# Another bank for the third transposition of probabilities, a split first gate chunk and another order of drains in a fused attention and feed-forward kernel

## The chip, the cores and the metric

The kernel runs on one core of a Trainium2 chip. The metric is the device time of one execution in microseconds (us). One execution was also taken by the hardware profiler, and all rows below are from it.

## The reference

The input x has 32 × 64 = 2048 tokens of 256 channels, and each batch of 64 tokens has a context of 64 positions with 64 channels. The block is a cross attention of 16 heads followed by a gated feed-forward network, each with a layer norm before it and a residual around it:

```
h   = layernorm(x)
q   = rope(einsum(h @ Wq.T, w_kc_q)); q_r = q @ W_qr     (per head)
kv  = rope(ctx);                      k_r = kv @ W_kr     (per head)
p   = softmax(q_r @ k_r.T);           c = p @ kv
x1  = x + (c @ w_kc_kv.T, heads side by side) @ Wo.T
h2  = layernorm(x1)
out = x1 + down(silu(gate(h2)) * up(h2))     (704 hidden channels, int weights with scales)
```

## The kernel before, in words

Products of weights are folded once at the start (`fold_a`, `fold_m`, `fold_n`), so that a tile needs a query product (a_w), a latent product (m_w), scores against the rotated context, and one projection of the context (n_w). Operands that must be precise are kept as a high half (rounded) and a low half (the rest); `THREE` lists the products high × high, high × low and low × high. Here the weights of the feed-forward network have no low half, and the code with `whole` leaves their low product out.

The 2048 tokens are eight tiles of 256. In step t the engines work on three tiles at once: the queries of tile t, the attention of tile u = t − 1 and the feed-forward network of tile v = t − 2. The queries are 12 units (n = 0 to 11, `q_unit`, line 1129): TensorE writes a unit to one of two banks, VectorE multiplies it with the rotation tables (`rope`, lines 831 and 832, its read counted by q_read), GpSimd adds the two parts (L447). After each three units comes a latent product (`to_latent`, L1167), whose result ScalarE copies (L534). Between the units the order of the other work is written out by hand for each engine: `body` is one step, `last` the work that is left after the eighth step. Each engine follows its own list and waits on semaphores.

The work of tile u: `scores` (L1198) in two halves, their maxima on VectorE (L860), the exponentials on ScalarE (L551, in the tail L563 and L569), the sums' inverses on VectorE (L879), the division on GpSimd (L453), four transpositions `turn_probs` (L1212), each copied to SBUF by ScalarE (`copy_prob_t`, L575), two products with the context `attend` (L1225), four context chunks split into halves (L580, L883), and two projections `project` (L1234).

The work of tile v: six chunks `gate_up` (L1260), each with 128 gate and 128 up columns (the sixth has half of that); ScalarE takes the tanh (L593); VectorE makes the product in two steps, `gate` (L919, L922, counted by gate_done); ScalarE rounds it to the high half (`high_hidden`, L599), GpSimd forms the low half (L462), and `down` (L1275) multiplies all with the last weights. x2, the normed x1, is turned by TensorE (`turn_x2`, L1242), copied by ScalarE (x2t_hi, L585) and its low half formed by VectorE (x2t_ready, L911). `begin_y` (L665) copies x1 to the output buffer.

PSUM has eight banks. Two hold query units (q_ps), one the latent product (lat_ps), and five (bank[0] to bank[4]) go round among everything else. The lists f_bank (gate chunks), s_bank (scores), p_bank (transposed probabilities), c_bank (context) and the others say which use gets which; lists with `_last` replace them for the last two tiles. An instruction that writes a bank waits until the last reader of what was in it is done. So the third transposition, in bank[3], waits for the product of gate chunk 4, in the same bank:

```
f_bank = [bank[0], bank[1], bank[1], bank[2], bank[3], bank[0]]
p_bank = [bank[1], bank[4], bank[3], bank[4]]
```

## Time and profile before

| | us |
|---|---|
| median of 3 runs | 423.9 |
| lowest and highest | 422.42, 424.57 |
| profiled execution, its own time | 423.44 |
| its span in the profile | 421.6 |
| TensorE busy in the span | 394.4 |

The profiled time counts the whole execution; the span runs from the first to the last instruction that the profiler shows. Busy time of TensorE (PE) is that of its matmuls; its weight loads (PEld) overlap them. Matmuls are pipelined: in the timeline the duration of a group runs a little into the next one, so the step from one start to the next is the cost of a group. Rows of the timeline show start, duration, engine, line, operation, tiles and, in brackets, how long the engine had stood idle and what ended that.

### The profile page before, as it was taken

How to read it: one execution, taken by the hardware profiler on the slowest of the kernel's cores; microseconds unless marked ns; L12 is line 12 of the kernel's file. 1: busy time of each engine (PE TensorE's matmuls, PEld its weight loads, DVE VectorE, ACT ScalarE, POOL GpSimd, SP SyncE). 2: the span in 40 equal slices, each digit the busy share in tenths (PEclk: the TensorE clock that was granted, in tenths of full speed). 3: DMA queues.
4: the chain of work that ended last, by engine and by line, in shares of the span. 5: the costliest groups of instructions: out<-in, count | busy, mean ns of one | idle time of the engine just before them, and what ended most of it. 6: DMA issues, size and time to landing. Idle time of an engine off the chain costs nothing.

```text
span 421.6 us, 12270 instructions
## 1 busy us (share of the span) xinstructions
PE 394.4 (94%) x4549; PEld 348.3 (83%) x4549; DVE 297.2 (70%) x661; ACT 205.8 (49%) x781; POOL 223.0 (53%) x224
## 2 busy tenths in 40 slices
PE   7999979899999999999999999999999999996985
PEld 6888767797879898898979988898979887975784
DVE  3569946586868876687768777687678686767554
ACT  3249629403862259413951267423950376328514
POOL 1259637343773458535763568335853578343324
PEclk9999989999999999999999999999999999999799
DMA  8995031102100031002200130002200110011000
GB/s 290 334 290 173 17 77 46 36 20 59 49 26 20 24 108 29 25 25 72 59 25 19 37 87 25 25 25 81 56 25 22 44 57 23 22 39 38 2 27 28
DMA packets 34111, 26.21 MB, mean 62 GB/s; under 512 B 12064, under 2 KB 33440, under 8 KB 34080
## 3 DMA queue, kind: packets, MB, share of 16 engines
q1 hardware_dynamic: 27936, 20.47, 16.7%
q10 hardware_dynamic: 6144, 5.32, 4.4%
q8 instruction: 21, 0.34, 0.4%
q14 instruction: 10, 0.08, 0.1%
HBM read 15.28 MB, written 2.10 MB: 41 GB/s over the span
## 4 chain that ended last, share of the span: by engine, by line
PE 57%; ACT 22%; DVE 12%; issue 6%; POOL 2%; SPq 1%; DMA 0%; POOLq 0%; ACTq 0%; DVEq 0%
PE banks L1144 18%; ACT prob L551 16%; PE banks L1234 10%; PE banks L1167 8%; PE banks L1260 4%; PE banks L1275 4%; PE banks L1225 4%; PE banks L1212 2%; DVE rowmax L860 2%; PE banks L1086 2%; DVE tanh_g L919 2%; ACT tanh_g L593 2%; DVE qsin L832 2%; DVE tanh_g L922 2%; PE banks L1385 1%
## 5 line engine op out<-in xcount | busy, mean ns | idle before, releaser
L1144 PE MATMUL banks<-xt,a_w 128*128 128x256 f32 x1152 | 159.8, 288 | 2.6 <-DVE a_w L941 1.6
L1144 PEld LDWEIGHTS banks<-xt,a_w 128*128 128x128 f32 x1152 | 143.6, 190 | 8.8 <-issue 3.6
L447 POOL TENSOR_TENSOR q_long<-q_long,qsin 128x512 f32<-128x512 f32 x64 | 83.2, 1300 | 105.3 <-DVE qsin L832 105.3
L551 ACT ACTIVATE prob<-banks,rowmax 128x64 f32<-128x64 f32 x224 | 69.1, 408 | 9.2 <-DVE rowmax L860 9.2
L534 ACT ACTIVATE latent<-banks 128x512 f32<-128x512 f32 (+1 forms) x39 | 20.4, 544 | 96.4 <-PE banks L1167 96.4
L832 DVE TENSOR_TENSOR qsin<-banks,ropeq 128x512 f32<-128x512 f32 x96 | 65.3, 680 | 0.0
L831 DVE TENSOR_TENSOR q_long<-banks,ropeq 128x512 f32<-128x512 f32 x64 | 43.8, 685 | 26.2 <-PE banks L1144 25.3
L551 ACT ACTIVATION_READ_ACCUMULATOR prob<-banks,rowmax 128x1 f32 x224 | 61.1, 302 | 0.0
L447 POOL TENSOR_TENSOR q_mixed<-q_mixed,qsin 128x512 f32<-128x512 f32 x32 | 41.0, 1281 | 30.5 <-DVE qsin L832 30.3
L1260 PE MATMUL banks<-x2t,gu_w 128*128 128x256 f32 x352 | 52.2, 292 | 3.4 <-DVE x2t L911 2.0
L1260 PEld LDWEIGHTS banks<-x2t,gu_w 128*128 128x128 f32 x352 | 45.0, 191 | 10.2 <-issue 5.0
L1234 PEld LDWEIGHTS banks<-n_w,ctx_t 128*128 128x128 f32 x384 | 46.4, 188 | 3.1 <-DVE ctx_t L883 2.7
L1234 PE MATMUL banks<-n_w,ctx_t 128*128 128x256 f32 x384 | 48.7, 283 | 0.0
L453 POOL TENSOR_TENSOR prob<-prob,rinv 128x512 f32<-128x512 f32 x32 | 33.3, 1044 | 5.1 <-DVE rinv L879 5.1
L883 DVE TENSOR_TENSOR ctx_t<-banks,ctx_t 128x512 fp32r<-128x512 f32 x32 | 21.2, 685 | 20.5 <-ACT ctx_t L580 20.5
L462 POOL TENSOR_TENSOR hid<-tanh_g,hid 128x256 fp32r<-128x256 f32 x40 | 29.3, 732 | 9.6 <-ACT hid L599 9.6
L593 ACT ACTIVATE tanh_g<-banks,half_gate 128x256 f32<-128x256 f32 (+1 forms) x48 | 25.4, 530 | 18.0 <-PE banks L1260 18.0
L1167 PE MATMUL banks<-q_long,m_w 64*64 64x256 f32 x512 | 34.0, 380 | 0.0
L919 DVE SCALAR_TENSOR_TENSOR tanh_g<-tanh_g,banks 128x256 f32<-128x256 f32 (+1 forms) x48 | 20.0, 416 | 18.4 <-ACT tanh_g L593 18.4
L599 ACT ACTIVATE hid<-tanh_g 128x256 fp32r<-128x256 f32 (+1 forms) x48 | 22.2, 463 | 21.7 <-DVE tanh_g L922 21.4
L831 DVE TENSOR_TENSOR q_mixed<-banks,ropeq 128x512 f32<-128x512 f32 x32 | 22.1, 689 | 10.2 <-PE banks L1144 9.6
L1212 PE MATMUL banks<-ident,prob 128*128 128x128 f32 x128 | 20.6, 288 | 8.9 <-DVE tanh_g L922 5.7
(94 smaller groups left out, 533.3 us busy)
## 6 DMA issues: line engine op xcount, KB each, us to landing
q_short<-q_mixed SPq DMA_DIRECT2D x256, 32.0 KB, 1.9
xn<-in_x SPq DMA_DIRECT2D x8, 256.0 KB, 3.0
wq_in<-in_wq SPq DMA_DIRECT2D x8, 256.0 KB, 6.7
wq_in<-in_wo_t ACTq DMA_DIRECT2D x4, 512.0 KB, 5.2
xres<-in_x SPq DMA_DIRECT2D x8, 256.0 KB, 2.6
out_y<-y SPq DMA_DIRECT2D x16, 128.0 KB, 1.7
wkcq_in<-in_w_kc_q SPq DMA_DIRECT2D x8, 192.0 KB, 6.5
gu_in<-in_gate_up_t ACTq DMA_DIRECT2D x2, 704.0 KB, 7.8
```

The lines of the kernel that those rows point to most:

```text
L447: pool.tensor_tensor(q, q, qsin[:, n % 2, :], ALU.add).then_inc(q_summed, 1)
L453: pool.tensor_tensor(e, e, r, ALU.mult).then_inc(prob_ready, 1)
L462: pool.tensor_tensor(hid[:, LO, j, :], tanh_g[:, j % 3, :], hid[:, HI, j, :].bitcast(F32), ALU.subtract).then_inc(hid_ready, 1)
L551: last = act.activation(prob[:, b, cols], s_bank[2 * (b // 2) + g % 2][:, at:at + S], ACT.Exp, bias=rowmax[:, b, g:g + 1], accum_out=rowsu ...
L593: act.activation(tanh_g[0:rows, j % 3, :], of_tile(f_bank, f_last, u, j)[0:rows, 0:TILE], ACT.Tanh, scale=half_gate[0:rows, j:j + 1]).then ...
L831: dve.tensor_tensor(by_position(rotated(n)), q, table(0), ALU.mult)
L832: dve.tensor_tensor(by_position(qsin[:, n % 2, :].rearrange("p (c n) -> p c n", c=2)), q[:, ::-1], table(1), ALU.mult).then_inc(q_read, 1)
L1144: mm = pe.matmul(q_ps[n % 2][:, half * TILE:(half + 1) * TILE], a_w[:, ws, k, g, kind, half, :], xt[:, xs, k, :], start=(i == 0), stop=(i ...
L1167: mm = pe.matmul(lat_banks(t, g, (e,))[DC * p:DC * p + DC, 0, :], m_w[rows, c, 2 * g + p, :], q, start=(c == 2), stop=(c == 1))
L1212: mm = pe.transpose(of_tile(p_bank, p_last, u, b)[:, cols], prob[:, b, cols], ident[:])
L1234: mm = pe.matmul(of_tile(o_bank, o_last, u, s)[:, 0:DIM], ctx_t[:, xs, s, p, :], n_w[:, ws, p, :], start=(i == 0), stop=(i == len(steps) - 1))
L1260: mm = pe.matmul(ps[:, col:col + TILE], gu_w[:, ws, k, at:at + P], x2t[:, xs, k, :], start=(i == 0), stop=(i == len(steps) - 1))
```

## The change

Bank lists: the third transposition goes to bank[1] (behind the copy of the first) and the context chunks 1 and 3 change places. `attend(u, s)` waits for gate chunk 4 (s = 0) or 5 (s = 1). Lists of the last two tiles change too. `gate_up(v, 0)` starts on the high half of x2 in the steps, and meets the wait for the low half before its last two products of the gate part. VectorE makes gate 1 after the first maxima, and gate 4 and 5 both after rotation 6. ScalarE makes the first exponentials before the copy of hidden 1, and the sixth tanh before the copy of hidden 4. `last` has another order on TensorE, ScalarE and VectorE.

```diff
@@ -169,19 +169,19 @@
         fold_banks = [by_bank[:, 3:5], by_bank[:, 6:8]]
         f_bank = [bank[0], bank[1], bank[1], bank[2], bank[3], bank[0]]
         s_bank = [bank[2], bank[3], bank[4], bank[0]]
-        p_bank = [bank[1], bank[4], bank[3], bank[4]]
-        c_bank = [bank[2], bank[1], bank[0], bank[3]]
+        p_bank = [bank[1], bank[4], bank[1], bank[4]]
+        c_bank = [bank[2], bank[3], bank[0], bank[1]]
         o_bank = [bank[2], bank[4]]
         d_bank = [bank[0], bank[4]]
         x2_bank, x_bank, kv_bank = [bank[1]], bank[2], bank[3]
 
-        f_last = {NT - 2: [q_ps[0], q_ps[1], bank[1], lat_ps, bank[1], q_ps[1]],
-                  NT - 1: [bank[3], bank[1], lat_ps, bank[4], bank[0], q_ps[0]]}
+        f_last = {NT - 2: [q_ps[0], bank[1], lat_ps, bank[1], lat_ps, bank[1]],
+                  NT - 1: [bank[2], bank[3], bank[1], bank[4], bank[0], lat_ps]}
         p_last = {NT - 1: [bank[2], bank[3], bank[4], bank[0]]}
         c_last = {NT - 1: [q_ps[1], q_ps[0], bank[2], bank[3]]}
         o_last = {NT - 1: [bank[4], bank[0]]}
-        d_last = {NT - 2: [q_ps[0], q_ps[1]], NT - 1: [q_ps[1], bank[2]]}
-        x2_last = {NT - 1: [bank[2]]}
+        d_last = {NT - 2: [q_ps[1], q_ps[0]], NT - 1: [bank[2], bank[3]]}
+        x2_last = {NT - 1: [lat_ps]}
 
         def of_tile(banks, last_banks, tile, n=0):
 
@@ -683,8 +683,8 @@
                     if n == 3 and attention:
                         exp(u, 1)
                     if n == 6 and ending:
+                        tanh(v, 5)
                         high_hidden(v, 4)
-                        tanh(v, 5)
                     if n in (4, 7, 10) and not (n == 4 and attention or peeled(t, 0)):
                         copy_latent(t, n // QC - 1)
                     if n == 7 and attention:
@@ -692,10 +692,12 @@
                         copy_ctx(u, 0)
                         copy_prob_t(u, 3)
                         copy_ctx(u, 1)
-                    if 1 <= n <= 2 and ending:
-                        high_hidden(v, n - 1)
+                    if n == 1 and ending:
+                        high_hidden(v, 0)
                     if n == 2 and attention:
                         exp(u, 0)
+                    if n == 2 and ending:
+                        high_hidden(v, 1)
                     if 4 <= n <= 5 and ending:
                         high_hidden(v, n - 2)
                     if n == 0 and ending:
@@ -746,29 +748,29 @@
                 copy_latent(u, GROUPS - 1)
                 tanh(v, 0)
                 high_hidden(v, 0)
+                for s in range(SUBS):
+                    begin_y(v, s)
                 exp_even(u, 0)
                 exp_shifted(0)
                 tanh(v, 1)
                 exp_even(u, 1)
+                exp_shifted(1)
                 copy_prob_t(u, 0)
+                copy_prob_t(u, 1)
                 high_hidden(v, 1)
                 tanh(v, 2)
-                exp_shifted(1)
+                copy_ctx(u, 0)
+                copy_prob_t(u, 2)
+                copy_ctx(u, 1)
+                copy_prob_t(u, 3)
+                high_hidden(v, 2)
                 tanh(v, 3)
-                copy_prob_t(u, 1)
-                high_hidden(v, 2)
+                copy_ctx(u, 2)
+                copy_ctx(u, 3)
                 tanh(v, 4)
-                copy_ctx(u, 0)
-                copy_ctx(u, 1)
-                copy_prob_t(u, 2)
                 high_hidden(v, 3)
-                copy_prob_t(u, 3)
                 tanh(v, 5)
                 high_hidden(v, 4)
-                for s in range(SUBS):
-                    begin_y(v, s)
-                copy_ctx(u, 2)
-                copy_ctx(u, 3)
                 high_hidden(v, 5)
                 copy_x2t(u)
                 for j in range(HC):
@@ -977,11 +979,13 @@
                     if n == 11 and more:
                         split_xt(t + 1)
                     rope(t, n)
-                    if n < 2 and ending:
-                        gate(v, n)
+                    if n == 0 and ending:
+                        gate(v, 0)
                     if 1 <= n <= 2 and attention:
                         maxima(u, 2 * n - 2)
                         maxima(u, 2 * n - 1)
+                    if n == 1 and ending:
+                        gate(v, 1)
                     if 2 <= n <= 3 and attention:
                         inverses(u, n - 2)
                     if n == 3 and ending:
@@ -990,8 +994,11 @@
                         inverses(u, 2)
                     if n == 5 and attention:
                         inverses(u, 3)
-                    if 4 <= n <= 6 and ending:
-                        gate(v, n - 1)
+                    if n == 4 and ending:
+                        gate(v, 3)
+                    if n == 6 and ending:
+                        gate(v, 4)
+                        gate(v, 5)
                     if n == 7 and attention:
                         split_ctx(u, 0)
                         split_ctx(u, 1)
@@ -1033,26 +1040,27 @@
                 shift(u, 0)
                 maxima(u, 2)
                 maxima(u, 3)
+                shift(u, 1)
                 sums(u, 0)
                 inverses(u, 0)
                 inverses(u, 1)
-                shift(u, 1)
                 gate(v, 1)
-                gate(v, 2)
                 sums(u, 1)
                 inverses(u, 2)
                 inverses(u, 3)
-                gate(v, 3)
-                gate(v, 4)
+                gate(v, 2)
                 split_ctx(u, 0)
                 split_ctx(u, 1)
-                gate(v, 5)
+                gate(v, 3)
                 split_ctx(u, 2)
                 split_ctx(u, 3)
+                gate(v, 4)
+                residual(u, 0, True)
+                gate(v, 5)
+                norm2(u, 0)
+                residual(u, 1, True)
                 low_rest(v)
-                for s in range(SUBS):
-                    residual(u, s, True)
-                    norm2(u, s)
+                norm2(u, 1)
                 scale_down(v, 0)
                 split_x2t(u)
                 scale_down(v, 1)
@@ -1205,8 +1213,8 @@
                     pe.wait_ge(gate_done, HC * (u - 1) + 3)
                 if b == 1 and not last:
                     pe.wait_ge(exp_done, TB * u + 4)
-                if b == 2 and ending and not last:
-                    pe.wait_ge(gate_done, HC * (u - 1) + 5)
+                if b == 2 and not last:
+                    pe.wait_ge(prob_t_ready, TB * u + 1)
                 for i in range(BLK):
                     cols = slice(i * P, (i + 1) * P)
                     mm = pe.transpose(of_tile(p_bank, p_last, u, b)[:, cols], prob[:, b, cols], ident[:])
@@ -1216,7 +1224,7 @@
 
                 pe.wait_ge(prob_t_ready, TB * u + 2 * s + 2)
                 if ending and not last:
-                    pe.wait_ge(gate_done, HC * (u - 1) + 4 + 2 * s)
+                    pe.wait_ge(gate_done, HC * (u - 1) + 5 + s)
                 pe.sem_inc(attend_begun, 1)
                 for b in (2 * s, 2 * s + 1):
                     for quarter in range(2):
@@ -1245,8 +1253,10 @@
 
             def gate_up(v, j, whole, last=False):
 
-                if j == 0:
+                if j == 0 and last:
                     pe.wait_ge(x2t_ready, v + 1)
+                if j == 0 and not last:
+                    pe.wait_ge(x2t_hi, v + 1)
                 if j == 2 and not last:
                     pe.wait_ge(gate_done, HC * v + 2)
                 if j == 3 and not last:
@@ -1256,7 +1266,12 @@
                 parts = [(j * P, 0)] if j == HFULL else [(j * P, 0), (HID + HREST + j * P, TILE)]
                 for at, col in parts:
                     steps = [(k, ws, xs) for k in range(KX) for ws, xs in THREE if not (whole and ws == LO)]
+                    low_behind = j == 0 and col == 0 and not last
+                    if low_behind:
+                        steps.sort(key=lambda step: step[2] == LO)
                     for i, (k, ws, xs) in enumerate(steps):
+                        if low_behind and i == len(steps) - KX:
+                            pe.wait_ge(x2t_ready, v + 1)
                         mm = pe.matmul(ps[:, col:col + TILE], gu_w[:, ws, k, at:at + P], x2t[:, xs, k, :],
                                        start=(i == 0), stop=(i == len(steps) - 1))
                 mm.then_inc(gu_done, 1)
@@ -1345,31 +1360,32 @@
                 to_latent(u, GROUPS - 1)
                 gate_up(v, 0, whole, last=True)
                 scores(u, 0, True)
+                scores(u, 1, True)
                 gate_up(v, 1, whole, last=True)
-                scores(u, 1, True)
+                pe.wait_ge(lat_ready, GROUPS * NT)
                 gate_up(v, 2, whole, last=True)
-                gate_up(v, 3, whole, last=True)
                 turn_probs(u, 0, True, last=True)
                 turn_probs(u, 1, True, last=True)
-                pe.wait_ge(gate_done, HC * v + 3)
-                gate_up(v, 4, whole, last=True)
+                pe.wait_ge(gate_done, HC * v + 2)
+                gate_up(v, 3, whole, last=True)
                 attend(u, 0, True, last=True)
                 turn_probs(u, 2, True, last=True)
                 turn_probs(u, 3, True, last=True)
-                pe.wait_ge(ctx_ready, TB * u + 1)
-                gate_up(v, 5, whole, last=True)
+                pe.wait_ge(gate_done, HC * v + 3)
+                gate_up(v, 4, whole, last=True)
                 attend(u, 1, True, last=True)
                 project(u, 0)
+                pe.wait_ge(gate_done, HC * v + 4)
+                gate_up(v, 5, whole, last=True)
                 project(u, 1)
-                down(v, 0, whole)
+                for s in range(SUBS):
+                    down(v, s, whole, range(HC - 1))
                 turn_x2(u, 0)
-                down(v, 1, whole)
+                for s in range(SUBS):
+                    down(v, s, whole, range(HC - 1, HC))
                 turn_x2(u, 1)
                 for j in range(HC):
-                    if j == HC - 1:
-                        pe.wait_ge(y_ready, SUBS * v + 1)
                     gate_up(u, j, whole, last=True)
-                pe.wait_ge(y_ready, SUBS * v + 2)
                 for chunks in (range(HC - 1), range(HC - 1, HC)):
                     for s in range(SUBS):
                         down(u, s, whole, chunks)
```

## Rows read from the trace of the kernel before

**Rows 1.** The page: busy us of each engine; the chain of waits by line.

```profile
PE 394.4 (94%) x4549; PEld 348.3 (83%) x4549; DVE 297.2 (70%) x661; ACT 205.8 (49%) x781; POOL 223.0 (53%) x224
...
PE banks L1144 18%; ACT prob L551 16%; PE banks L1234 10%; PE banks L1167 8%; PE banks L1260 4%; PE banks L1275 4%; PE banks L1225 4%; PE banks L1212 2%; DVE rowmax L860 2%; PE banks L1086 2%; DVE tanh_g L919 2%; ACT tanh_g L593 2%; DVE qsin L832 2%; DVE tanh_g L922 2%; PE banks L1385 1%
```

**Rows 2.** Waits of TensorE: line, awaited work, us in total, times, longest.

```profile
PE banks L1212 <- DVE tanh_g L922: 5.7, 6, 1.0
...
PE banks L1260 <- DVE x2t L911: 2.0, 2, 1.4
```

**Rows 3.** Timeline of units 6 and 7 in one tile (start, us, ...).

```profile
210.39 1.66 PE L1144 MATMUL banks<-xt,a_w 128*128 128x256 f32 x12
...
211.39 0.81 ACT L575 ACTIVATE prob_t<-banks 128x512 f32<-128x512 f32 x1
...
212.24 0.72 PE L1260 MATMUL banks<-x2t,gu_w 128*128 128x256 f32 x4
...
213.36 0.48 DVE L922 SCALAR_TENSOR_TENSOR tanh_g<-tanh_g,scale_h,banks 128x256 f32<-128x256 f32 x1
...
213.75 0.68 DVE L831 TENSOR_TENSOR q_mixed<-banks,ropeq 128x512 f32<-128x512 f32 x1
...
213.89 0.66 PE L1212 MATMUL banks<-ident,prob 128*128 128x128 f32 x4 [0.93 <-DVE tanh_g L922]
...
217.24 1.04 PE L1225 MATMUL banks<-prob_t,kv_bd 64*64 64x256 f32 x16
```

**Rows 4.** Timeline: units 11 to 3 of the same tile, and the next tile's chunk 0.

```profile
190.35 1.65 PE L1144 MATMUL banks<-xt,a_w 128*128 128x256 f32 x12
...
192.01 1.21 PE L1260 MATMUL banks<-x2t,gu_w 128*128 128x256 f32 x8
...
199.32 1.28 DVE L860 TENSOR_REDUCE rowmax<-banks 128x8 f32<-128x512 f32 x2
199.43 0.42 ACT L599 ACTIVATE hid<-tanh_g 128x256 fp32r<-128x256 f32 x1 [2.79 <-DVE tanh_g L922]
...
200.96 1.69 PE L1144 MATMUL banks<-xt,a_w 128*128 128x256 f32 x12
...
202.49 1.11 PE L1260 MATMUL banks<-x2t,gu_w 128*128 128x256 f32 x8
...
238.47 1.22 PE L1260 MATMUL banks<-x2t,gu_w 128*128 128x256 f32 x8
```

**Rows 5.** Timeline of the tail.

```profile
380.60 0.48 DVE L922 SCALAR_TENSOR_TENSOR tanh_g<-tanh_g,scale_h,banks 128x256 f32<-128x256 f32 x1
...
381.72 0.31 ACT L563 ACTIVATE prob<-banks,rowmax 128x64 f32<-128x64 f32 x1 [0.18 <-DVE rowmax L860]
...
382.85 2.17 PE L1260 MATMUL banks<-x2t,gu_w 128*128 128x256 f32 x16
...
386.85 0.66 PE L1212 MATMUL banks<-ident,prob 128*128 128x128 f32 x4 [1.83 <-POOL prob L453]
...
389.83 2.07 PE L1260 MATMUL banks<-x2t,gu_w 128*128 128x256 f32 x8 [1.33 <-DVE tanh_g L922]
...
390.69 2.04 POOL L453 TENSOR_TENSOR prob<-prob,rinv 128x512 f32<-128x512 f32 x2 [1.44 <-DVE rinv L879]
...
391.83 1.99 PE L1225 MATMUL banks<-prob_t,kv_bd 64*64 64x256 f32 x16
...
396.84 0.71 ACT L665 ACTIVATE y<-x 128x256 f32<-128x256 f32 x2
...
397.46 5.94 PE L1234 MATMUL banks<-n_w,ctx_t 128*128 128x256 f32 x48
...
406.09 0.38 PE L1242 MATMUL banks<-ident,x2n 128*128 128x128 f32 x2
```

**Rows 6.** Two stretches of the tail: busy us (instructions) by engine, then TensorE's granted clock.

```profile
388.00:389.00 1.00, 0.50 (x4) 0.26 (x3) 0.16 (x1) 1.00 (x4) 0.48 (x1) 0.69 0.00 0
394.00:395.00 1.00, 1.00 (x6) 1.00 (x6) 0.49 (x1) 1.00 (x3) 0.00 (x0) 0.50 0.00 0
```

## The prediction

> **What bounds the kernel now.** I read the page's busy shares first. TensorE is busy 394.4 of 421.6 us, 94%; VectorE, ScalarE and GpSimd stay at 70%, 49% and 53% [rows 1]. TensorE is the resource, so a change can win only its idle time, time at a low clock, and the cost of single steps.
>
> I then read the list of waits for the idle time. Its largest entry is the transposition of probabilities (L1212) held by the gate product of VectorE (L922): 5.7 us, 6 times, never over 1.0 [rows 2]. The kernel is in its steady pattern for six tiles (t = 2 to 7), so this is one stall of about 0.95 us in each. A period is 46.46 us (gate chunk 0 starts at 192.01 and again at 238.47) [rows 4].
>
> The timeline of one tile shows the stall [rows 3]. The third transposition, `turn_probs(u, 2)`, starts at 213.89 after 0.93 us idle. It writes bank 3, which still holds gate chunk 4, and that chunk is read until the product L922 ends at 213.36 + 0.48 = 213.84. TensorE was through with chunk 5 at 212.24 + 0.72 = 212.96. The product is late because chunk 4's tanh comes behind ScalarE's exponentials; these are 16% of the chain of waits, the second largest share [rows 1].
>
> **The change, part by part.**
>
> *A. Bank of the third transposition.* It now goes to bank 1, with a wait for the first copy of probabilities, `copy_prob_t(u, 0)`. That copy ends at 211.39 + 0.81 = 212.20 [rows 3]; TensorE comes at 212.96. The margin is 0.76 us, so no wait should take the place of the old one. Behind the new wait stand, on TensorE, unit 7, the latent product and the rest of the tile. The context chunk that now ends in bank 1 is split before the second half of the projection starts, and x2 is turned into that bank only later, so nothing new waits there. The wait on gate chunk 4 moves to `attend(u, 0)`, at 217.24 [rows 3]; with TensorE 0.93 earlier that is 216.3. Removed: 6 × 0.93 = 5.6 us. Ends: 0 (the copy slips as far as the gate product was late) and 5.7.
>
> *B. Gate chunks 4 and 5 behind rotation 6.* The rotation began at 213.75, behind gate 4; its input is there when unit 6 ends, at 210.39 + 1.66 = 212.05 [rows 3]. It can start 1.7 us earlier, which keeps the next latent product, which waits for its read, from becoming the next stall. Gate 4 runs after the rotation's two steps (2 × 0.68 us from 212.05) and its own two (0.48 each, the row of L922) and ends near 214.4. That is 1.9 us ahead of its one urgent reader, `attend(u, 0)` at 216.3. Gate 5 ends 1 us after it, ahead of the second attend. Cost 0; without that cover it would be the excess, once per tile.
>
> *C. Maxima before gate 1, exponentials before the copy of hidden 1.* The maxima start at 199.32, behind the two steps of gate 1 [rows 4]. They move some 0.8 us forward, and `exp(u, 0)` no longer waits for the copy L599 at 199.43. Part of this is given back where ScalarE waits for the latent product of unit 4, so I expect `copy_prob_t(u, 0)` 0 to 0.8 us earlier, which adds to the margin of A. Moved back: gate 1 by the 1.28 us of the maxima, to about 200.7. TensorE's chunk 2 needs it at 202.49 [rows 4]: cover 1.8 us. The copy of hidden 1 and GpSimd's low half of it move back some 3 us; the exponentials don't wait for them. 0 on the path; what passes the cover of chunk 2 would be lost per tile.
>
> *D. Gate chunk 0 split.* It starts on the high half alone (x2t_hi) and meets x2t_ready behind two products of its first part. TensorE waited twice for the low half, 2.0 us in all, the longer one 1.4 in the tail [rows 2]; so the other, in the first of the six tiles, is 0.6. Two of the eight products that take 1.21 us cover 0.3 of it; I take 0.25. In the other five, unit 11 takes 192.01 − 190.35 = 1.66 us to its successor, and a unit with no such neighbour 202.49 − 200.96 = 1.53 [rows 4]; I take 0.1 each. Together 0.75. Ends: −0.3 (a loss, by estimate half of that 0.1 for each of six added waits) and 1.1.
>
> *E. The tail.* Up to the end of chunk 0 nothing changes. `scores(u, 1)` now comes directly behind `scores(u, 0)` and waits for gate 0, which ends at 380.60 + 0.48 = 381.08 [rows 5]; it ends near 382.2. Chunks 1 and 2 end at 384.4. On ScalarE `begin_y` twice (0.71 us) now stands ahead of the exponentials that began at 381.72: they begin some 0.53 later. The first transposition moves from 386.85 to 387.4, the second to 388.4 [rows 5]. From 384.4 to 388.8 TensorE has only these two (0.66 each). Before, it was as empty from 382.85 + 2.17 = 385.02 to 389.83. So I expect the same fall of the granted clock: 0.69 in 388 to 389, then 0.50, the lower level (1.2 GHz), up to 395 [rows 6].
>
> From there I gain. Chunk 3 needs gate 1 only, which is done by 387.4: it starts at 388.8, where the next chunk waited until 389.83. `attend(u, 0)` follows at 389.9 at the full clock and 390.8 at half (a chunk takes 1.21 or 2.07), against 391.83. GpSimd's probabilities for the third and fourth transposition hardly move (they end at 391.7 and 392.7), so these end at 393.2 or 394.3. Chunk 4 ends at 394.3 or 395.4, the second attend a us later. Half of the projection (5.94 for both halves), chunk 5 (0.6) and the other half follow without a gap: end 401.8 or 402.9, against 403.4. Twenty products of the down stage (0.124 each, as in the projection: 5.94 over 48), a turn and two more put the last x2 turn at 404.8 or 405.9, against 406.09 [rows 5]. Behind it stands the same chain of chunks on the other engines. Gain 1.3 or 0.2; I take 0.8, between them. Ends: −2.6 (the third rival) and 1.7, if the late exponentials cost nothing.
>
> **Sum**, on the profiled execution's 423.44 us (span 421.6): 5.6 + 0.75 + 0.8 = 7.15, so 416.3. The median of the runs shown, 423.9, is 0.46 above the profiled time; I take **416.4**, near the profiled one.
>
> The Trainium skill ("TensorE: Matmul & The Clock Gate", Part 1: The HAM clock gate) says that the throttled level is the default and that activity releases it. The trace agrees: 0.50 after the near-empty stretch, full again behind gapless work. By that rule a gap that the new order leaves in the tail would cost twice, as idle time and as a low clock behind it. The third and the last of the rivals are this, as mechanisms of this kernel and priced from rows.
>
> **The rivals.**
>
> *1. The stall is replaced in part.* ScalarE's copy becomes the wait. For: ScalarE's share of the chain of waits; the margin is only 0.76 us. Against: C moves the copy forward. If it ended 1.2 us later (213.4), 0.48 would be won per tile, 2.9 in all: 423.44 − 2.9 − 0.75 − 0.8 = 419.0. 10%.
>
> *2. The stall is replaced in full*, by the copy or another wait of that chain, so that the change doesn't do what it says: 423.44 − 1.55 = 421.9, no change. Against: the list of waits has nothing else of that size in these tiles. 4%.
>
> *3. The loop wins, the tail loses.* The clock stays half until the first half of the projection is through. Its 2.97 us take 1.7 times as long (2.07 over 1.21), 2.1 us more, and the late exponentials add 0.5: tail +2.6, 423.44 − 6.35 + 2.6 = 419.7. Against: the empty stretch is no longer than before. 10%.
>
> *4. Slower.* The clock stays half from 388 to the end. Place: TensorE's work after 397.46. Price at the ratio 1.7 less one: 0.7 × 5.94 = 4.2 for the projection, 0.7 × 2.7 = 1.9 for the 22 products of the first down stage, for the last tile's six chunks 2.07 instead of the 0.96 that VectorE spends on each (twice 0.48), 6.6, and 1.9 for the last down stage: 14.6. With 6.35 won before it, 423.44 − 6.35 + 14.6 = 431.7. It decides once the loss passes 6.35, that is, once the low clock outlasts the projection and the first down stage (6.1). For: gaps remain in TensorE's work. Against: it rose by itself before 397 with gaps of the same kind. 4%.
>
> **How the numbers follow.** The forecast has 72%, with its own range 414.4 to 418.2 (A 5.2 to 5.7, D −0.1 to 1.1, the tail 0 to 1.7, and about 1 us for the spread of runs). Rivals 1 and 3 reach to 419.7. I give 414.4 to 419.2. About 0.5%, 2.1 us, is what a measurement of this kernel can tell from no change. Faster by more: the forecast and rivals 1 and 3, less 2% for cases at the edge, 0.90. Within: rival 2 and that edge, 0.06. Slower: rival 4, 0.04.
>
> **What would show it.** A: no idle time before L1212 put down to L922, the third transposition directly behind chunk 5, and a period near 45.4 us. B: rotation 6 right behind unit 6, `attend(u, 0)` without idle time. C: the maxima ahead of gate 1 and the first exponential some 0.8 us earlier after unit 1. D: chunk 0 of the first such tile idle for 0.35 us or less. E: the last x2 turn 0.2 to 1.3 us earlier when counted from chunk 0 of the last stage, with a spell of half clock of about the old length. Wrong would be a new row of TensorE waiting for L575 of several us, a period over 46 us, or half clock beyond the projection.

## The result, and the profile after

The changed kernel takes 412.9 us in the median of 4 runs (412.11 to 414.94), beside 423.16 for the kernel before. The ratio is 0.9745 with a 95% interval of 0.9709 to 0.9782: some 10.3 us faster. I had predicted 416.4, 7.5 us faster, with a range from 414.4; the direction was right, the size too small, and the time lies below the range. Measured again later it took 413.78 (6 runs, ratio 0.9769, 0.9731 to 0.9807), still below.

The page of the changed kernel, its span and the busy line that answers to [rows 1]:

```profile
span 411.6 us, 12270 instructions
...
PE 388.8 (94%) x4549; PEld 345.9 (84%) x4549; DVE 295.9 (72%) x661; ACT 205.7 (50%) x781; POOL 223.1 (54%) x224
```

TensorE's share is 94% as before, of a shorter span: its busy time fell by 5.6 us as well, so what went is not only time that the page counts as idle. The list of TensorE's waits (line, awaited work, us in total, times, longest), where lines have moved down by 2 to 16 (L1220 is the transposition, L1275 the gate chunk, L924 the gate product's second step):

```profile
PE banks L1220 <- POOL prob L453: 3.0, 2, 2.7
...
PE banks L1275 <- DVE x2t L913: 1.8, 2, 1.4
PE banks L1220 <- ACT prob L551: 0.9, 1, 0.9
...
PE banks L1206 <- DVE tanh_g L924: 0.5, 1, 0.5
```

The row of 5.7 us for the gate product [rows 2] is gone, and no new wait for ScalarE's copies of the probabilities (L575) has come. The longest row, for GpSimd's division, belongs to the tail. The same units of the same tile as in [rows 3], in the timeline (start, us, engine, line, ...):

```profile
206.55 0.67 ACT L575 ACTIVATE prob_t<-banks 128x512 f32<-128x512 f32 x1
...
207.40 0.73 PE L1275 MATMUL banks<-x2t,gu_w 128*128 128x256 f32 x4
207.42 0.69 DVE L833 TENSOR_TENSOR q_mixed<-banks,ropeq 128x512 f32<-128x512 f32 x1 [0.45 <-PE banks L1152]
...
207.97 0.60 PE L1220 MATMUL banks<-ident,prob 128*128 128x128 f32 x4
...
208.32 1.67 PE L1152 MATMUL banks<-xt,a_w 128*128 128x256 f32 x12
...
209.07 0.48 DVE L924 SCALAR_TENSOR_TENSOR tanh_g<-tanh_g,scale_h,banks 128x256 f32<-128x256 f32 x1
...
209.92 0.66 PE L1175 MATMUL banks<-q_short,m_w 64*64 64x256 f32 x8
...
211.26 1.04 PE L1233 MATMUL banks<-prob_t,kv_bd 64*64 64x256 f32 x16
```

The third transposition starts at 207.97, right behind chunk 5 (207.40) and with no idle time in brackets. The copy that it waits for ended at 206.55 + 0.67 = 207.22. Rotation 6 (L833) starts at 207.42, before the gate products, and the product of chunk 4 ends at 209.55, ahead of `attend(u, 0)` at 211.26.

I measure the period from the latent product at the start of one step to that of the next. In the changed kernel these start at 143.65 and 188.52: 44.87 us. In the kernel before it was 46.47. Both are also the means of the five periods from t = 2 to the step t = 7; the periods below are such means. Where the 10.0 us between the two spans (421.6 and 411.6) went, by starts of the same work in the two traces:

| stretch | before, us | after, us | difference |
|---|---|---|---|
| start to the first of these latent products (t = 2) | 100.21 | 98.79 | −1.42 |
| six tiles, to the latent product of the tail | 276.73 | 267.28 | −9.45 |
| tail, to the last x2 turn | 29.15 | 27.95 | −1.20 |
| last x2 turn to the last group of the down stage | 9.55 | 9.67 | +0.12 |
| from there to the end of the span | 5.96 | 7.91 | +1.95 |

The prediction had 6.35 for the loop and 0.8 for the tail. The loop gave half as much again.

### The profile page after: what moved, and what is told of

The parts are those of the page before. It is cut to its first block, busy times and chain, and to the rows that moved or that the text cites. A ratio compares the mean times of both kernels' runs of the same rounds, so it can differ in the third digit from the quotient of the medians.

```text
span 411.6 us, 12270 instructions
## 1 busy us (share of the span) xinstructions
PE 388.8 (94%) x4549; PEld 345.9 (84%) x4549; DVE 295.9 (72%) x661; ACT 205.7 (50%) x781; POOL 223.1 (54%) x224
## 4 chain that ended last, share of the span: by engine, by line
PE 81%; DVE 6%; ACT 3%; issue 3%; DMA 2%; POOL 2%; SPq 1%; POOLq 0%; ACTq 0%; DVEq 0%
PE banks L1152 30%; PE banks L1242 11%; PE banks L1175 10%; PE banks L1275 10%; PE banks L1290 4%; PE banks L1233 4%; PE banks L1206 4%; PE banks L1220 4%; PE banks L1094 2%; DMA wkcq_in<-in_w_kc_q 1%; SPq L384 1%; DVE kvs L844 1%; ACT prob L551 1%; DVE tanh_g L924 1%; DVE qsin L834 1%
## 5 line engine op out<-in xcount | busy, mean ns | idle before, releaser
L1152 PE MATMUL banks<-xt,a_w 128*128 128x256 f32 x1152 | 158.2, 286 | 3.0 <-DVE a_w L943 2.1
L551 ACT ACTIVATE prob<-banks,rowmax 128x64 f32<-128x64 f32 x224 | 67.6, 355 | 22.4 <-DVE rowmax L862 22.4
L534 ACT ACTIVATE latent<-banks 128x512 f32<-128x512 f32 (+1 forms) x39 | 19.5, 520 | 87.2 <-PE banks L1175 86.8
L833 DVE TENSOR_TENSOR q_long<-banks,ropeq 128x512 f32<-128x512 f32 x64 | 43.9, 686 | 24.4 <-PE banks L1152 24.0
L447 POOL TENSOR_TENSOR q_mixed<-q_mixed,qsin 128x512 f32<-128x512 f32 x32 | 41.0, 1281 | 27.8 <-DVE qsin L834 27.6
L551 ACT ACTIVATION_READ_ACCUMULATOR prob<-banks,rowmax 128x1 f32 x224 | 55.5, 250 | 0.0
L1275 PE MATMUL banks<-x2t,gu_w 128*128 128x256 f32 x352 | 52.0, 291 | 1.8 <-DVE x2t L913 1.8
L1275 PEld LDWEIGHTS banks<-x2t,gu_w 128*128 128x128 f32 x352 | 45.4, 191 | 7.3 <-issue 5.0
L593 ACT ACTIVATE tanh_g<-banks,half_gate 128x256 f32<-128x256 f32 (+1 forms) x48 | 23.9, 498 | 16.9 <-PE banks L1275 16.9
L833 DVE TENSOR_TENSOR q_mixed<-banks,ropeq 128x512 f32<-128x512 f32 x32 | 21.8, 681 | 12.4 <-PE banks L1152 12.1
L1175 PEld LDWEIGHTS banks<-q_long,m_w 64*64 64x64 f32 x512 | 20.0, 133 | 7.6
L1290 PE MATMUL banks<-down_w,hid 128*128 128x256 f32 x176 | 25.4, 290 | 0.9 <-POOL hid L462 0.9
```

The lines of the kernel that those rows point to most:

```text
L447: pool.tensor_tensor(q, q, qsin[:, n % 2, :], ALU.add).then_inc(q_summed, 1)
L551: last = act.activation(prob[:, b, cols], s_bank[2 * (b // 2) + g % 2][:, at:at + S], ACT.Exp, bias=rowmax[:, b, g:g + 1], accum_out=rowsu ...
L593: act.activation(tanh_g[0:rows, j % 3, :], of_tile(f_bank, f_last, u, j)[0:rows, 0:TILE], ACT.Tanh, scale=half_gate[0:rows, j:j + 1]).then ...
L833: dve.tensor_tensor(by_position(rotated(n)), q, table(0), ALU.mult)
L1152: mm = pe.matmul(q_ps[n % 2][:, half * TILE:(half + 1) * TILE], a_w[:, ws, k, g, kind, half, :], xt[:, xs, k, :], start=(i == 0), stop=(i ...
L1175: mm = pe.matmul(lat_banks(t, g, (e,))[DC * p:DC * p + DC, 0, :], m_w[rows, c, 2 * g + p, :], q, start=(c == 2), stop=(c == 1))
```

## The experiments

I first looked for the missing 3 us step by step, from start to start. Two theories: that of the prediction (the idle times in brackets are the stalls, and edits without one cost nothing), and that of the steps (a step from start to start is longer than its own work wherever the next weight load couldn't go ahead, whether or not TensorE's list shows a wait; its figures were read from the trace of the changed kernel). Periods below are read as above, from latent product to latent product; the kernel before has 46.47, the changed one 44.87. Times are medians, with the ratio to the kernel before, measured beside them.

**The bank alone** (`bank_only`).

```diff
-        p_bank = [bank[1], bank[4], bank[3], bank[4]]
-        c_bank = [bank[2], bank[1], bank[0], bank[3]]
+        p_bank = [bank[1], bank[4], bank[1], bank[4]]
+        c_bank = [bank[2], bank[3], bank[0], bank[1]]
-                if b == 2 and ending and not last:
-                    pe.wait_ge(gate_done, HC * (u - 1) + 5)
+                if b == 2 and not last:
+                    pe.wait_ge(prob_t_ready, TB * u + 1)
-                    pe.wait_ge(gate_done, HC * (u - 1) + 4 + 2 * s)
+                    pe.wait_ge(gate_done, HC * (u - 1) + 5 + s)
```

> The kernel before with the bank of the third transposition and the two waits that belong to it alone. Theory of the prediction (the stall is what stands in brackets before L1212, 0.93 us a tile): period 45.53 us, time 5.6 us below the kernel before. Theory of the steps (a stall is the step from the start of chunk 5 to the start of the third transposition, 1.65 us before and 0.57 after, and the unit behind it starts 0.07 sooner): period 45.3 us, time 6.9 us below. Rival (rotation 6, still behind gate 4, becomes the next wait, of the latent product): at least 0.1 us of idle time before the latent product in each tile, period 45.5 to 45.8 us.

Measured: 418.26 us, ratio 0.9897 (0.986 to 0.9934); period 45.77. The stall is gone, but the rival came: the list of waits has a new row (the latent product, here L1167, for rotation 6), and the timeline shows why.

```profile
PE banks L1167 <- DVE qsin L832: 2.2, 6, 0.4
```

```profile
164.97 0.48 DVE L922 SCALAR_TENSOR_TENSOR tanh_g<-tanh_g,scale_h,banks 128x256 f32<-128x256 f32 x1
...
165.97 0.68 DVE L832 TENSOR_TENSOR qsin<-banks,ropeq 128x512 f32<-128x512 f32 x1
...
166.80 0.66 PE L1167 MATMUL banks<-q_short,m_w 64*64 64x256 f32 x8 [0.35 <-DVE qsin L832]
```

Gate 4 ends at 164.97 + 0.48, rotation 6 only behind it at 165.97 + 0.68 = 166.65, and the latent product starts at 166.80. So 0.37 us of idle time per tile took the place of the stall.

**Bank and gate order** (`bank_gate`): the edit above and

```diff
-                    if 4 <= n <= 6 and ending:
-                        gate(v, n - 1)
+                    if n == 4 and ending:
+                        gate(v, 3)
+                    if n == 6 and ending:
+                        gate(v, 4)
+                        gate(v, 5)
-                        high_hidden(v, 4)
                         tanh(v, 5)
+                        high_hidden(v, 4)
```

> The kernel before with the new bank of the third transposition and gate chunks 4 and 5 both behind rotation 6, without the other edits. Theory of the prediction: the stall of 0.93 us a tile goes and nothing takes its place, period 45.54 us. Theory of the steps: the step from chunk 5 to the third transposition falls from 1.65 to 0.57 us and the one behind it by 0.07, period 45.32 us; the wait of the latent product for rotation 6 that the bank alone left (0.37 us a tile) is gone. Rival: rotation 6 is not the whole cover, and a wait of the second attend for gate 5 or of the copy of probabilities appears; period above 45.6 us.

Measured: 417.41 us, ratio 0.9838 (0.9783 to 0.9893); period 45.34. That is 1.13 us per tile; over the six tiles, up to the latent product of the tail, it is 6.88 us (276.73 before, 269.85 here), 1.15 each: the value of the steps (1.15) and not of the bracket (0.93). The new wait for rotation 6 is gone.

**Gate order alone** (`gate_only`): only the second of these edits.

> The kernel before with only gate chunks 4 and 5 behind rotation 6 (and the sixth tanh ahead of the copy of hidden 4): the third transposition still waits in bank 3 for the product of chunk 4. Theory of the prediction: that product now ends behind a rotation of 1.36 us, some 0.5 us later, and the stall grows by it: period 46.9 to 47.0 us, 3 us slower than the kernel before. Rival: rotation 6 is earlier, so the latent product has less to wait for, and the two cancel; period 46.4 to 46.5 us.

Measured: 426.37 us, ratio 1.0049 (1.0017 to 1.0081), slower; period 47.02. The stall grew as expected, from 5.7 to

```profile
PE banks L1215 <- DVE tanh_g L922: 8.8, 6, 1.5
```

So the order is a loss of 0.55 us per tile without the bank, and worth 0.43 (45.77 − 45.34) with it.

**The first exponentials' order alone** (`order_only`).

```diff
-                    if n < 2 and ending:
-                        gate(v, n)
+                    if n == 0 and ending:
+                        gate(v, 0)
...
+                    if n == 1 and ending:
+                        gate(v, 1)
-                    if 1 <= n <= 2 and ending:
-                        high_hidden(v, n - 1)
+                    if n == 1 and ending:
+                        high_hidden(v, 0)
                     if n == 2 and attention:
                         exp(u, 0)
+                    if n == 2 and ending:
+                        high_hidden(v, 1)
```

> The kernel before with only the maxima ahead of gate 1 and the first exponentials ahead of the copy of hidden 1. Theory of the prediction: ScalarE's chain is 0 to 0.8 us earlier, nothing else moves on TensorE; the stall before the third transposition shrinks by as much, so a period of 45.7 to 46.46 us. Theory of the steps: besides that, the 0.20 us per tile that the changed kernel saves between chunk 3 and chunk 4 (unit 5 starting sooner behind a latent copy that ScalarE makes sooner) belong to this order: gaps chunk 3 to unit 5 of 1.05 instead of 1.13 us and unit 5 to chunk 4 of 1.40 instead of 1.52 us. Rival: these 0.20 us come from another edit; the two gaps stay at 1.13 and 1.52 us.

Measured: 422.22 us, ratio 0.9967 (0.9943 to 0.999); period 46.13. The stall fell only a little, to

```profile
PE banks L1216 <- DVE tanh_g L924: 4.9, 6, 0.9
```

that is 0.13 us per tile of the 0.34. The other 0.2 is where the theory of the steps had it: chunk 3 to unit 5 takes 1.05 us (158.24 to 159.29), unit 5 to chunk 4 1.41 (160.70).

**The changed kernel without that order** (`no_max`): these lines as in the kernel before, the rest as changed.

> The changed kernel with the maxima and the first exponentials in the order of before. Theory of the prediction: this order costs nothing on TensorE's path, period 44.87 us as in the changed kernel. Theory of the steps: unit 5 waits again for a latent copy that ScalarE makes late, 0.20 us a tile: gaps 1.13 and 1.52 us around unit 5, period 45.07 us, 1.2 us slower than the changed kernel. Rival: without the earlier chain the copy of probabilities also comes later than TensorE, and idle time before the third transposition returns, period above 45.2 us. The tail is the new one: if its last store ends 1.9 us later than in the old tail's traces here too (3.3 instead of 1.4 us of waiting for the store), that belongs to the tail; if it is 1.4, the changed kernel's trace had it by chance.

Measured: 414.43 us, ratio 0.9755 (0.9698 to 0.9812); period 45.11, 0.24 above the changed kernel, with mean gaps of 1.17 and 1.53 around unit 5 (1.05 and 1.41 in the changed kernel) and no idle time before the third transposition. The order is worth 0.21 to 0.25 us per tile in the changed kernel too; its two moves, on VectorE and on ScalarE, were not run apart. What it does shows in the kernel before and after it, at unit 5, which may only start when ScalarE has copied the latent product (L534). First before:

```profile
160.31 0.72 ACT L534 ACTIVATE latent<-banks 128x512 f32<-128x512 f32 x1
...
161.08 1.47 PEld L1144 LDWEIGHTS banks<-xt,a_w 128*128 128x128 f32 x12
161.08 1.68 PE L1144 MATMUL banks<-xt,a_w 128*128 128x256 f32 x12
...
162.60 1.10 PE L1260 MATMUL banks<-x2t,gu_w 128*128 128x256 f32 x8
```

then after:

```profile
157.06 0.60 ACT L534 ACTIVATE latent<-banks 128x512 f32<-128x512 f32 x1
...
157.85 1.48 PEld L1152 LDWEIGHTS banks<-xt,a_w 128*128 128x128 f32 x12
157.97 1.57 PE L1152 MATMUL banks<-xt,a_w 128*128 128x256 f32 x12
...
159.37 1.10 PE L1275 MATMUL banks<-x2t,gu_w 128*128 128x256 f32 x8
```

Before, the copy ends at 161.03, and unit 5's first weight load (PEld) and first matmul start together at 161.08. After, ScalarE is free in time, the copy ends at 157.66, and the weight load goes at 157.85, 0.12 ahead of the matmul. TensorE counts as busy in both, and its list of waits has no row for it. The list for the weight loads (PEld) has a wait of theirs for this copy, but only 0.2 us once in the kernel before; in `low_only`, below, it is 0.9 us in five.

**The split of chunk 0 alone** (`low_only`): the wait for x2t_ready becomes one for x2t_hi, the products with the high half come first, and x2t_ready is waited for before the last two of the gate part.

> The kernel before with only the first gate chunk split at the wait for the low half. Theory of the prediction: 0.1 us per tile and 0.25 in the first, 0.75 us in all, period 46.36 us. Theory of the steps: 0.25 us per tile (unit 11 to chunk 0 1.49 instead of 1.66 us, chunk 0 to the latent product 1.07 instead of 1.15 us), period 46.2 us, time 1.3 to 1.5 us below the kernel before. Rival: TensorE only waits for the same exponentials afterwards, as the stall before the third transposition hangs on a chain that this edit doesn't start sooner: the stall grows by what chunk 0 wins, and the period stays at 46.46 us.

Measured: 421.85 us, ratio 0.9956 (0.9924 to 0.9988); period 46.29. The latent product comes 0.24 us sooner after unit 11, as the steps said, but the period falls by 0.18 only. The rival did not come: the stall stands with 5.7 us as before. Of the difference, 0.03 went into the step ahead of unit 5. First the weight load of chunk 0 in the kernel before and the row of its list of waits, then the changed kernel:

```profile
192.01 1.01 PEld L1260 LDWEIGHTS banks<-x2t,gu_w 128*128 128x128 f32 x8 [0.21 <-DVE x2t L911]
```

```profile
PEld banks L1260 <- DVE x2t L911: 3.5, 7, 1.7
```

```profile
185.95 1.65 PE L1152 MATMUL banks<-xt,a_w 128*128 128x256 f32 x12
...
186.87 0.69 DVE L913 TENSOR_TENSOR x2t<-banks,x2t 128x512 fp32r<-128x512 f32 x1
187.33 1.05 PEld L1275 LDWEIGHTS banks<-x2t,gu_w 128*128 128x128 f32 x8
187.44 1.15 PE L1275 MATMUL banks<-x2t,gu_w 128*128 128x256 f32 x8
...
188.52 0.66 PE L1175 MATMUL banks<-q_short,m_w 64*64 64x256 f32 x8
```

Unit 11 to chunk 0 takes 1.49 us (1.66 before), chunk 0 to the latent product 1.08 (1.15), and the weight load at 187.33 is ahead of the matmul; before, both started at 192.01. The weight loads thus waited seven times for the low half, where [rows 2] has two waits of the matmuls. The low half is ready at 186.87 + 0.69 = 187.56, so with the old wait it would have been this late again.

**The old tail** (`no_tail`), with all edits of the loop: the lists of the last two tiles and the three functions `last` as in the kernel before.

> The changed kernel with the tail (the order behind the eighth step and the banks of the last two tiles) of the kernel before. Theory of the prediction: the new tail is worth 0.8 us, so this is 0.8 us slower than the changed kernel, some 413.7. From the two traces, lat product of the tail to the last down stage 38.70 before and 37.62 after: 1.1 us slower. Rival: the end of the last store, 2 us later in the changed kernel's trace, belongs to the new tail, and this one ends 1 us faster than the changed kernel.

Measured: 413.02 us, ratio 0.9768 (0.9726 to 0.981): no different from the changed kernel in time, though in the trace the last x2 turn comes 29.15 us after the tail's latent product, not 27.95. So I ran both once more, side by side (`after_again`, `no_tail_again`).

> The changed kernel once more, beside the next one, to tell chance from cause where the trace of the changed kernel differs outside the loop: the first latent product of t = 1 at 8.4 to 8.5 us after the one before it (9.81 in the trace of before), and the last store landing after a wait of 3.3 us (1.4 in the trace of before). Theory of chance: either value can come in either kernel. Rival (the new tail makes the store late): the wait is 3.0 us or more again here and 1.5 us or less in the kernel with the old tail.

> The changed kernel with the tail of the kernel before, once more. By the traces up to the last down stage it should be 1.1 us slower than the changed kernel; the first comparison of times had the two alike (413.02 and 412.9). Theory of the prediction: 0.8 to 1.2 us slower. Rival (the new tail gives its gain back in the last store): alike or faster.

Measured: 413.78 us (412.09 to 415.46, 6 runs) for the changed kernel and 414.21 us (413.24 to 415.9, 6 runs) with the old tail. The difference of 0.43 is smaller than the spread of either, so the times don't show what the tail is worth. The traces do up to the last store, as far as the low clock below allows. The store's landing comes in two lengths whatever the kernel: SyncE's wait for the store in the trace of the changed kernel, of the same kernel again, and of the old tail again:

```profile
SPq L421 <- DMA out_y<-y: 3.3, 1, 3.3
```

```profile
SPq L421 <- DMA out_y<-y: 1.5, 1, 1.5
```

```profile
SPq L421 <- DMA out_y<-y: 3.2, 1, 3.2
```

The same kernel has both values, and the old tail now has the long one.

**The tail's output copies later** (`late_y`).

```diff
-                for s in range(SUBS):
-                    begin_y(v, s)
                 exp_even(u, 0)
...
                 tanh(v, 2)
+                for s in range(SUBS):
+                    begin_y(v, s)
                 copy_ctx(u, 0)
```

> The changed kernel with ScalarE's two copies for the output of the tail (0.71 us) behind the third tanh instead of ahead of the exponentials. Theory of the prediction: they put the exponentials off by 0.4 to 0.5 us, and the tail's chain hangs on these: the last x2 turn comes 27.5 instead of 27.95 us after the tail's latent product, time 0.4 us lower. Rival: the tail hangs on gate 1 and the second half of the exponentials through other waits, and the clock falls for as long; the last x2 turn stays at 27.9 us or later.

Measured: 413.59 us (ratio 0.9732, 0.9674 to 0.979); the last x2 turn at 27.67. The copies cost 0.28 us where they stand, less than the 0.4 to 0.5 expected, and not to be seen in the time.

**Chunk 3 into the gap** (`fill_only`, one run) and **with GpSimd's order and the later copies** (`tail_fill`).

```diff
                 gate_up(v, 2, whole, last=True)
+                gate_up(v, 3, whole, last=True)
                 turn_probs(u, 0, True, last=True)
                 turn_probs(u, 1, True, last=True)
                 pe.wait_ge(gate_done, HC * v + 2)
-                gate_up(v, 3, whole, last=True)
```

The banks: chunks 3 and 5 in q_ps[1], the first context chunk and first down product in bank[1], chunk 2 of the last tile in q_ps[1]. `tail_fill` also has the edit of `late_y`, and GpSimd's `probs(u, 2)` and `probs(u, 3)` ahead of `low_hidden(v, 1)`.

> The changed kernel with chunk 3 of the tail directly behind chunk 2 alone. If the tail hangs on the divisions of GpSimd, the last x2 turn stays at 27.9 us after the tail's latent product although TensorE's first idle stretch is 1.07 us shorter; if it hangs on TensorE's own order, it comes 1 us sooner. The granted clock falls as before if the near-empty stretch, now from the end of chunk 3 to the first attend, is still about 4 us.

> The changed kernel with three more moves in the tail: chunk 3 directly behind chunk 2, in a bank of its own, so that it fills 1.07 of the 2.7 us in which TensorE waits for the first probabilities; GpSimd's division of the third and fourth probabilities ahead of its low half of hidden 1, 0.7 us sooner; and the output copies of ScalarE behind the third tanh. Theory (the tail hangs on the chain from the exponentials through the division to the third and fourth transposition): the last x2 turn comes 26.0 to 27.3 instead of 27.95 us after the tail's latent product, time 0.6 to 2 us lower. Rival (the half clock decides): the empty stretch is only moved, the clock falls for as long, and the last x2 turn stays at 27.6 us or later.

Measured: `fill_only` 413.66 us, last x2 turn at 27.77, 0.18 us sooner and not the 1 us that TensorE's own order would have given; in this one run the third transposition, at 381.01, then waits for GpSimd's divisions (two from 379.92, 2.04 us together). `tail_fill` 412.68 us (410.5 to 414.37, 6 runs), ratio 0.9734 (0.9692 to 0.9776); the last x2 turn at 28.37, later than in the changed kernel. As the rival said, it stays later than 27.6: TensorE's low clock lasted twice as long as in the changed kernel. That the moves made it so is not shown, as `no_max`, with the changed kernel's own tail, has the long spell too. By time it is no different from the changed kernel beside it, so I have no version that is clearly faster.

The length of that spell is what the tails differ by most. Summed over stretches of half a us in the traces:

| kernel | tail | time at half clock, us | tail's latent product to last x2 turn, us |
|---|---|---|---|
| before | old | 6.8 | 29.15 |
| `no_tail`, `no_tail_again` | old | 6.8, 6.8 | 29.15, 29.21 |
| `low_only` | old | 3.4 | 28.85 |
| changed, `after_again` | new | 3.4, 3.4 | 27.95, 27.96 |
| `no_max` | new | 6.8 | 28.75 |
| `late_y` | new, copies later | 3.4 | 27.67 |
| `fill_only` | new, chunk 3 earlier | 3.4 | 27.77 |
| `tail_fill` | new, three moves | 6.8 | 28.37 |

At equal spells the new tail is worth 0.4 us (long: 29.15 against 28.75) to 0.9 (short: 28.85 against 27.95), and the three moves of `tail_fill` 0.4 (28.75 against 28.37). The four kernels that the table leaves out have the old tail and the long spell. So the long one came in seven of eight traces of the old tail and in two of six of the new one and its variants; whether the new tail makes it rarer is not shown by so few.

## Why the prediction was right or wrong

**A, the bank: right mechanism, wrong size.** I took 0.93 us, the idle time in brackets. It counts from the modelled end of chunk 5, whose four products stand with 0.72 us in [rows 3]. In the changed kernel the next start follows 0.57 after theirs (207.40 to 207.97), before it was 1.65 (212.24 to 213.89): the stall was 1.08, and the transposition itself, whose weights were not loaded ahead, cost another 0.07 (0.42 to the next start before, from 213.89 to 214.31, and 0.35 after; its weight load began with its first matmul at 213.89 before, and 0.11 ahead of it, at 207.86, after). Six times 1.15 is 6.9 us, not 5.6. `bank_gate` has 6.88. The Trainium skill ("Perfetto Trace Analysis", Tensor Engine Instruction) says that the end time of a matmul is estimated from its size, a model and not a measurement; these rows agree, with 0.72 written and 0.57 taken. The margin of the copy held: it ended at 207.22, and TensorE came at 207.97.

**B, the gate order: right.** I costed it at nothing in company of A, said that it keeps the rotation from being the next stall, and had the worth of its absence open. `bank_only` shows 0.37 us of that wait per tile, and 0.43 in all. Gate 4's cover held: 209.55 against 211.26.

**C, the exponentials' order: the step that failed outright.** I put 0 on TensorE's path and named only what might be lost by it. It gives 0.21 to 0.25 us per tile, 1.3 to 1.5 us in all, by a wait that the matmuls' list does not show: unit 5 behind the latent copy. I had even written that ScalarE meets the latent copy at unit 4, as something that takes time back from ScalarE, and had not asked who waits for that copy. The other part, an earlier chain, is there too (the stall in `order_only` is 0.13 shorter) but no longer matters once A is in.

**D, the split: right mechanism, wrong size.** 0.1 per tile in the later tiles should have been 0.24. I compared unit 11's 1.66 us with the 1.53 of another unit; its own step without the wait is 1.49. I had taken the waits for the low half from the matmuls' list alone. And I left out that chunk 0 itself is shorter (1.08 instead of 1.15). In the first tile I took 0.25; from the start of unit 0 to the latent product it is 3.59 before (96.62 to 100.21) and 3.48 after (95.31 to 98.79), so 0.11, as the products wait for the low half all the same.

**E, the tail: within its ends, in part by luck.** I took 0.8, between 0.2 for the half clock and 1.3 for the full one; the trace has 1.20, and 0.4 to 0.9 at equal spells of the low clock. The times of whole runs differ by 0.1 and 0.4 us, within their spread. Its rows, in the same order as in the prediction (tail's latent product, first transposition, chunk 3, first and second attend, last x2 turn):

```profile
366.07 0.66 PE L1175 MATMUL banks<-q_short,m_w 64*64 64x256 f32 x8 [0.85 <-POOL q_long L447]
...
376.29 0.66 PE L1220 MATMUL banks<-ident,prob 128*128 128x128 f32 x4 [2.69 <-POOL prob L453]
...
377.92 2.06 PE L1275 MATMUL banks<-x2t,gu_w 128*128 128x256 f32 x8
...
379.90 1.55 PE L1233 MATMUL banks<-prob_t,kv_bd 64*64 64x256 f32 x16
...
383.80 1.09 PE L1233 MATMUL banks<-prob_t,kv_bd 64*64 64x256 f32 x16
...
394.02 0.44 PE L1250 MATMUL banks<-ident,x2n 128*128 128x128 f32 x2
```

Counted from the latent product, the first transposition comes at 10.2 us (9.9 before), chunk 3 at 11.9, and the first attend at 13.8, where before it was 14.9. The clock fell as predicted, to the lower of its two levels (0.50, 1.2 GHz), near the end of a stretch from 373.6 to 377.9 in which TensorE had only two transpositions (columns as in [rows 6]; the number before the last two is the granted clock),

```profile
377.00:378.00 1.00, 0.71 (x5) 0.71 (x5) 0.57 (x1) 0.89 (x2) 0.23 (x1) 0.73 0.00 0
378.00:380.00 2.00, 2.00 (x14) 1.78 (x16) 0.79 (x4) 1.27 (x3) 0.72 (x2) 0.50 0.00 0
380.00:381.00 1.00, 1.00 (x12) 0.64 (x16) 0.50 (x2) 0.00 (x0) 1.00 (x3) 0.56 0.06 16
381.00:382.00 1.00, 1.00 (x16) 0.42 (x4) 0.00 (x0) 0.47 (x1) 1.00 (x2) 1.00 0.00 0
```

but it was back by 380.9, after 3.4 us, while before it stayed low for all of the stretch from 389 to 395:

```profile
389.00:395.00 6.00, 5.17 (x30) 3.83 (x31) 3.76 (x10) 3.07 (x8) 2.97 (x4) 0.50 0.01 3
395.00:396.00 1.00, 1.00 (x8) 0.80 (x6) 0.80 (x2) 1.00 (x3) 0.12 (x1) 0.89 0.00 0
```

I gave the time for either clock and said that the spell would be of the old length; it was half as long, and so the gain came out near my value for the full clock. With the long spell the same tail gained 0.4 (`no_max`); that this trace had the short one is the luck in it.

**The rivals.** None came in the changed kernel. What the first says (a wait in the place of part of the stall) came in `bank_only`, from rotation 6 and not from the copy. Low clock beyond the start of the projection, the third, came in no trace; the spell was long in `no_max` and `tail_fill`, which cost the tail 0.8 us (28.75 against 27.95). The second and the fourth had no part.

**Together.** The six tiles, from the latent product of t = 2 to that of the tail, take 276.73 us in the kernel before, 269.85 in `bank_gate`, 268.79 in `no_max` and 267.28 in the changed kernel: 6.88 for A with B, 1.06 for D and 1.51 for C, in all 9.45. The 0.11 of D's first tile lies before them. The prediction's 6.35 for these edits falls short by 3.1. The first and the last row of the table of stretches (−1.42 and +1.95) were not predicted; they come and go between traces, as told below, and nearly cancel. The range failed because its end for A (5.7) took the listed idle time as an upper bound, when it is a lower one, and because C had no place in it.

## What to carry to other kernels

Measure a stall of TensorE from start to start, against the same group where nothing holds it up: the bracket leaves out what the modelled end hides (0.15 us here) and what a weight load loses that could not go ahead (0.07 to 0.25). Look for groups whose weight load and matmul start at the same moment: each may be a wait that the matmuls' list of waits shows too small or not at all. Read the list of the weight loads beside it: there the wait for the low half stood with 3.5 us in seven, not 2.0 in two. Two such waits per tile (unit 5, chunk 0) made two thirds of what the prediction missed. Of an edit that makes another engine earlier, ask not only what that engine loses or gains but who waits for each thing it makes on the way.

## What the runs showed of the hardware that I had not expected

A wait that is met just as TensorE arrives still cost 0.2 to 0.25 us here: with the copy ending 0.05 us before the matmul's start, unit 5 with its neighbours took 0.21 longer than with a copy that ended 0.31 before it, and unit 11 with chunk 0 took 0.24 longer where chunk 0 waited for the low half.

The low clock in the tail lasted about 3.4 or about 6.8 us in all fourteen traces, and the same tail had both (27.95 and 28.75 us to the last x2 turn). What decides it within one tail was not tested.

Two pieces outside the loop have two values, and in both it is the landing of a transfer. SyncE waits 1.4 to 1.5 or 3.0 to 3.5 us for the last store, and the same kernel has both. And the second latent product of t = 1 is held for 0.7 to 1.3 us in four of fourteen traces, with no other engine named:

```profile
PE banks L1170 <- issue: 1.5, 2, 1.3
```

(of these 1.5 us, 1.3 are that one; the row is that of `bank_gate`). This product also waits for eight of SyncE's copies into q_short. In these four traces, and in no other, the last of them took 3.1 to 3.7 us from its issue to its landing, where the rest took 1.8 to 2.1, and the product started 0.09 us after it had landed (77.54 and 77.63 us in the kernel before). `bank_only` has the same program on TensorE and no such row, so TensorE's edits alone don't set it; why a landing is late stays open. Together these are over 3 us, more than any single edit but the first, so a time of a single run says little about edits of this size, and the periods of the loop, the same to 0.1 us from tile to tile, say more.
